# Two graph layers with attention: where sums, products, key rows, weights and fetches are done

## The diff under test

- The column sum of the first layer's result moves from GpSimd to VectorE.
- The query is computed by one F32 product for each chunk; the halves, VectorE's subtraction and the split of the query weights go (`HALVES = 0`).
- The key of each edge as a row on all partitions comes from memory by a broadcast DMA for four tiles at a time; the TensorE product that made it goes.
- The second layer's weights are loaded in the attention, one load every four tiles.
- 60 of the 80 own-row fetches stay in the sort; 20 are issued in the attention, one at every other tile.
- The source tables are built at step 95 of their job (before 84), the destination tables at step 86 (before 94).
- GpSimd starts its gathers in the attention without waiting for the clearing of buffers, except the own rows.

```diff
-        HIST, SCAN, BASE, NODES, RANK, ROWS_AT, LAST = 0, 18, 22, 24, 27, {js: 84, jd: 94}, 4 + 48 + 104
+        HIST, SCAN, BASE, NODES, RANK, ROWS_AT, LAST = 0, 18, 22, 24, 27, {js: 95, jd: 86}, 4 + 48 + 96
...
                 g.dma_start(cut_d.rearrange("(t e) -> t e", t=T), cut_rows[:, :]).then_inc(cut_out, 16)
-                for t in range(T):
+                g.dma_start(keys_d[:, :], wide[:, 0, :]).then_inc(keys_out, 16)
+                for t in range(OWN_FIRST):
                     g.indirect_dma_start(s.own_row[:, t:t + 1], None, filler_d,
...
                         dve.wait_ge(js.rows_turned, 1)
+                        dve.wait_ge(keys_out, 16)
...
             def _(pool):
                 g = nc.gpsimd
-                pool.wait_ge(cleared, 1)
...
+                    if (x := at(0)) and x.num % 2 == 0 and x.num // 2 < T - OWN_FIRST:
+                        t = OWN_FIRST + x.num // 2
+                        g.indirect_dma_start(s.own_row[:, t:t + 1], None, filler_d,
...
-                        pool.wait_ge(summed, x.num)
-                        g.tensor_tensor(acc[0][:, :], acc[0][:, :], x1[u][:, :], ALU.add).then_inc(summed, 1)
...
+            @block.sync
+            def _(sp):
+                def body(at):
+                    if (x := at(3)) and x.num % NEXT == 0:
+                        k, m = x.num // NEXT, x.num // NEXT % 2
+                        if k >= 2:
+                            sp.wait_ge(group_ready, NEXT * (k - 1))
+                        sp.dma_start(keys[m][:, :, :], keys_d[x.num:x.num + NEXT, :].rearrange("(a t) e -> a t e", a=1)
+                                     .to_broadcast([SLOTS, NEXT, SLOTS])).then_inc(keys_in[m], 16)
+                        if 2 <= k < 2 + len(w.loads):
+                            w.loads[k - 2](sp)
...
+                def in_whole(x, chunks):
+                    for k in chunks:
+                        last = t_.matmul(q_p[0:SLOTS, 0:D], whole[x.num % 2][:, (k - HALVES) * SLOTS:(k + 1 - HALVES) * SLOTS],
+                                         s.wq_whole[:, k - HALVES, :], start=(k == 0), stop=(k == KC - 1))
+                    return last
...
-                        pe.wait_ge(lo_ready, x.num + 1)
+                        pe.wait_ge(turned_kept, x.num + 1)
                         pe.wait_ge(prod_ready, x.num)
-                        query(x, (0, 1))
+                        if HALVES:
+                            pe.wait_ge(lo_ready, x.num + 1)
+                            in_halves(x)
+                        else:
+                            in_whole(x, (0, 1))
...
-                        pe.wait_ge(group_ready, x.num)
-                        t_.matmul(keys_p[0:SLOTS, 0:SLOTS], column(s.key, x).to_broadcast([SLOTS, SLOTS]),
-                                  c.ident[0:SLOTS, 0:SLOTS], start=True, stop=True).then_inc(keys_ready, 1)
-                        query(x, (2, 3)).then_inc(q_ready, 1)
+                        in_whole(x, range(HALVES or 2, KC)).then_inc(q_ready, 1)
...
-                        a.copy(hi[x.num % 2][:, :], turned_p[:, 0:KC * SLOTS]).then_inc(hi_ready, 1)
+                        if HALVES:
+                            a.copy(hi[x.num % 2][:, :], turned_p[:, 0:cols]).then_inc(hi_ready, 1)
+                        a.copy(whole[x.num % 2][:, :], turned_p[:, cols:KC * SLOTS]).then_inc(turned_kept, 1)
...
-                    if x := at(1):
+                    if HALVES and (x := at(1)):
                         dve.wait_ge(hi_ready, x.num + 1)
...
                         v.tensor_tensor(acc[1][:, :], acc[1][:, :], sq_p[0:SLOTS, 0:D], ALU.add).then_inc(summed_sq, 1)
+                        dve.wait_ge(summed, x.num)
+                        v.tensor_tensor(acc[0][:, :], acc[0][:, :], x1[x.num % R][:, :], ALU.add).then_inc(summed, 1)
...
-                        v.tensor_scalar(group[x.num % R][:, :], keys_p[0:SLOTS, 0:SLOTS], column(s.key, x), None,
+                        v.tensor_scalar(group[x.num % R][:, :], keys[m][:, x.num % NEXT, :], column(s.key, x), None,
                                         ALU.is_equal).then_inc(group_ready, 1)
...
             @block.sync
             def _(sp):
-                w.load(sp)
-
```

More of the change, by code:

```diff
@@ L31 @@
 M = 256
+HALVES = 0
+OWN_FIRST = 60
+NEXT = 4
 GROUP = 5
@@ L221, with __init__ @@
 class SplitWeights:
-    def __init__(self, nc, semaphores, name, hi, lo, w_d, col, raw, scale=1.0):
+    def __init__(self, nc, semaphores, name, hi, lo, w_d, col, raw):
         self.nc, self.from_d = nc, w_d.rearrange("(k p) n -> p k n", p=128)[:, :, col:col + D]
-        self.hi, self.lo, self.raw, self.scale = hi, lo, raw, scale
+        self.hi, self.lo = hi, lo
+        self.raw = raw
         self.loaded, self.high, self.split = (semaphores.take(f"{name}_{m}") for m in ("loaded", "high", "split"))
@@ L234, in act @@
         act.wait_ge(self.loaded, 16)
-        self.nc.scalar.mul(self.hi[:, :, :], self.raw[:, :, :], self.scale).then_inc(self.high, 1)
+        self.nc.scalar.copy(self.hi[:, :, :], self.raw[:, :, :]).then_inc(self.high, 1)
     def dve(self, dve):
         dve.wait_ge(self.high, 1)
-        self.nc.vector.scalar_tensor_tensor(self.lo[:, :, :], self.raw[:, :, :], self.scale,
-                                            self.hi[:, :, :].bitcast(F32), ALU.mult, ALU.subtract) \
-            .then_inc(self.split, 1)
+        self.nc.vector.tensor_tensor(self.lo[:, :, :], self.raw[:, :, :], self.hi[:, :, :].bitcast(F32),
+                                     ALU.subtract).then_inc(self.split, 1)
     def pe(self, pe):
@@ L260, in unrolled, with source_tables @@
         body(lambda k: Tile(period, 0, s + k, ring) if 0 <= s + k < T else None)
-def source_tables(nc, ctx):
+def source_tables(nc, ctx, n):
     o = Buffers()
@@ L273, in source_tables @@
     o.cut = keep("cut", [128, E], BF16)
-    o.wq_hi, o.wq_lo = keep("wq_hi", [128, KC, D], F32R), keep("wq_lo", [128, KC, D], F32R)
+    o.filler_at = keep("filler_at", [SLOTS, T], I32)
+    o.wq_hi, o.wq_lo, o.wq_whole = n.w_hi, n.w_lo, keep("wq_whole", [128, KC - HALVES, D])
     return o
@@ L289, in __init__ @@
         self.tmp, self.tmp2 = own("tmp", [ROWS, T]), own("tmp2", [ROWS, T])
-        self.tmp_i = own("tmp_i", [SLOTS, T], I32)
+        self.tmp_i = own("tmp_i", [SLOTS, T], I32) if which else None
         self.rows = own("rows", [T, ROWS + 2, 2], I32)
@@ L303, in __init__, with sort_and_project @@
         self.scattered, self.rows_in = c.pool_dma(f"{tag}_scattered"), c.pool_dma(f"{tag}_rows_in")
-def sort_and_project(nc, ctx, c, s, d, x_d, w_d, src_d, dst_d, kv_d, pairs_d, filler_d, cut_d):
+def sort_and_project(nc, ctx, c, s, d, x_d, w_d, src_d, dst_d, kv_d, pairs_d, filler_d, cut_d,
+                     keys_d):
     SPAN = GROUP * ROWS
@@ L332, in sort_and_project @@
         running = sb("running", [128, T * T + 1])
-        wq = SplitWeights(nc, semaphores, "wq", s.wq_hi, s.wq_lo, w_d, 0,
-                                 running[:, 1:KC * D + 1].rearrange("p (k n) -> p k n", k=KC), DH ** -0.5)
+        wq_raw = running[:, 1:KC * D + 1].rearrange("p (k n) -> p k n", k=KC)
+        wq_in, wq_high, wq_scaled, wq_split = (sem(m) for m in ("wq_in", "wq_high", "wq_scaled", "wq_split"))
         X = 3
@@ L365, in sort_and_project @@
         keys_in = ring(3, sem, "keys_in")
-        pads_out, filler_out, filler_in, cut_out, cut_in = (c.pool_dma(f"a_{m}") for m in (
-            "pads_out", "filler_out", "filler_in", "cut_out", "cut_in"))
+        pads_out, filler_out, filler_in, cut_out, cut_in, keys_out = (c.pool_dma(f"a_{m}") for m in (
+            "pads_out", "filler_out", "filler_in", "cut_out", "cut_in", "keys_out"))
         near, far = sb("near", [T, ROWS + 2]), sb("far", [T, ROWS + 2])
@@ L391, in _ @@
                 wv.load(sp)
-                wq.load(sp)
+                sp.dma_start(wq_raw, w_d.rearrange("(k p) n -> p k n", p=128)[:, :, 0:D]).then_inc(wq_in, 16)
                 def key_rows():
@@ L471, in _ @@
                 g.dma_start(s.cut[0:H, :], cut_d.rearrange("(a e) -> a e", a=1).to_broadcast([H, E])).then_inc(cut_in, 16)
-                pool.wait_ge(filler_in, 16 * T)
+                pool.wait_ge(filler_in, 16 * OWN_FIRST)
                 pool.wait_ge(cut_in, 16)
@@ L582, in sorting @@
                         if n == WQ_AT + 4:
-                            wq.act(act)
+                            act.wait_ge(wq_in, 16)
+                            if HALVES:
+                                a.mul(s.wq_hi[:, 0:HALVES, :], wq_raw[:, 0:HALVES, :], DH ** -0.5).then_inc(wq_high, 1)
+                            a.mul(s.wq_whole[:, :, :], wq_raw[:, HALVES:KC, :], DH ** -0.5) \
+                                .then_inc(wq_scaled, 1)
                         for j in jobs:
@@ L781, in source_rows @@
                         dve.wait_ge(j.rows_turned, 1)
-                        for i, table in enumerate((s.key, s.near_end, s.end, s.src_row, s.dst_row, filler_at)):
```

(83 more changed lines are left out.)

9 lines of the change are left out of this document (4 added, 5 removed).

## The program it belongs to

```python
q, k, v = jnp.split(x @ W, [512, 1024], axis=-1)
q = (q * 64 ** -0.5).reshape(n, 8, 64)
qs, ks, vs = q[src], k[dest], v[dest]
aw = jnp.einsum('ehf,ehf->eh', qs, ks)
m = jax.ops.segment_max(aw, src, num_segments=n)
e = jnp.exp(aw - m[src])
alpha = e / jax.ops.segment_sum(e, src, num_segments=n)[src]
out = jax.ops.segment_sum(alpha[:, :, None] * vs, src, num_segments=n)
x = _layernorm(x + out.reshape(n, 512))
# layer two: batchnorm (so column sums of x and x*x), edge means,
# convolution, attention with random features, batchnorm, layernorm
```

## Where the time went without the edit

| what | value |
|---|---|
| median of three runs | 1898.1 us (1891.61 to 1898.76) |
| profiled execution, its own time | 1900.01 us |
| profiled execution, span | 1898.2 us |
| first stage (projection and sort) | until about 643 us |
| attention | about 643 to 1190 us |
| gather and sum by destination | about 1190 to 1344 us |
| column sum on GpSimd, mean of one (900 to 1200 us) | 1291 ns |
| the 1x8 product of VectorE, mean of one (same stretch) | 888 ns |
| VectorE busy in 900 to 1000 us | 91.32 us |
| TensorE busy in the same stretch | 81.72 us |
| GpSimd busy in the same stretch | 83.08 us |
| ScalarE busy in the same stretch | 72.85 us |

### One profiled run, no edit

The page is one execution under the profiler, slowest core; times in us unless marked ns, Lnnn a source line. Parts: engine busy times, 40 slices in busy tenths (PEclk is TensorE's granted clock), DMA queues, the critical chain, the costliest instruction groups (busy, mean ns, idle before and its releaser), DMA issues. The chain is left out here.

```text
span 1898.2 us, 25810 instructions
## 1 busy us (share of the span) xinstructions
PE 1602.2 (84%) x7407; PEld 1147.3 (60%) x7407; DVE 1201.9 (63%) x2747; ACT 845.7 (45%) x2119; POOL 1100.7 (58%) x982
## 2 busy tenths in 40 slices
PE   6999999279999688888888888479779999997887
PEld 4778778167888555555555555357536777774222
DVE  4656565152222289999999998346435676676886
ACT  2232223011111167777777776334224444443775
POOL 0047887777777378888888886557003222223970
PEclk9999999689999899999999999689868999998997
DMA  4355446234444466666666664599303333332997
GB/s 138 114 157 130 103 114 160 49 84 116 133 128 128 125 195 192 195 193 197 197 195 193 193 195 146 172 316 373 144 2 106 116 116 112 117 114 86 295 292 223
DMA packets 146632, 301.73 MB, mean 159 GB/s; under 512 B 41098, under 2 KB 41114, under 8 KB 146484
## 3 DMA queue, kind: packets, MB, share of 16 engines
q0 software_dynamic: 61760, 137.51, 24.9%
q1 hardware_dynamic: 73572, 142.09, 24.3%
q10 hardware_dynamic: 11160, 20.48, 3.6%
HBM read 204.58 MB, written 102.95 MB: 162 GB/s over the span
## 5 line engine op out<-in xcount | busy, mean ns | idle before, releaser
L1700 POOL DMA_INDIRECT v_total<-group_sums,d_sum_row x80 | 86.3, 1079 | 271.4 <-PE v_turned_p L1748 198.1
L624 ACT COPY a_kv<-a_k_p 125x512 f32<-125x512 f32 x80 | 46.9, 586 | 433.6 <-PE a_k_p L253 433.6
L852 DVE TENSOR_TENSOR a_lo<-a_turned_p,a_hi 128x500 fp32r<-128x500 f32 x80 | 54.2, 677 | 208.0 <-ACT a_hi L629 208.0
L458 POOL DMA_INDIRECT nodes_without_edges<-node_i,a_empty_at x80 | 98.1, 1226 | 141.7 <-issue 141.7
L251 PE MATMUL b_q_p<-s_wq_hi,b_hi 128*126 128x512 f32 x320 | 141.1, 441 | 0.4 <-DVE b_qk L1122 0.4
L251 PE MATMUL a_v_p<-a_wv_hi,a_hi 128*125 128x512 f32 x320 | 136.7, 427 | 0.0
L251 PE MATMUL a_k_p<-a_wk_hi,a_hi 128*125 128x512 f32 x320 | 130.8, 409 | 3.7 <-DVE a_lo L852 1.8
L251 PE MATMUL v_conv_p<-n_w_hi,v_hi 128*125 128x512 f32 x320 | 132.1, 413 | 1.7 <-DVE y L1801 1.3
L252 PE MATMUL a_k_p<-a_wk_lo,a_hi 128*125 128x512 f32 x320 | 128.1, 400 | 0.0
L253 PE MATMUL a_k_p<-a_wk_hi,a_lo 128*125 128x512 f32 x320 | 128.0, 400 | 0.0
L253 PE MATMUL b_q_p<-s_wq_hi,b_lo 128*126 128x512 f32 x320 | 127.9, 400 | 0.0
(11 more groups left out here) (359 smaller groups left out, 4644.4 us busy)
## 6 DMA issues: line engine op xcount, KB each, us to landing
key_value_rows<-a_kv SPq DMA_DIRECT2D x80, 448.0 KB
group_sums<-g_total SPq DMA_DIRECT2D x80, 252.0 KB
a_xn<-in_x SPq DMA_DIRECT2D x80, 224.0 KB
v_x<-x_rows SPq DMA_DIRECT2D x80, 224.0 KB
f_x<-x_rows SPq DMA_DIRECT2D x80, 224.0 KB
out<-y ACTq DMA_DIRECT2D x40, 448.0 KB
a_keys<-in_src SPq DMA_DIRECT2D x16, 312.5 KB, 4.1
a_keys<-in_dst SPq DMA_DIRECT2D x16, 312.5 KB, 3.9
```

Source lines behind the costliest of these rows:

```text
L458: g.indirect_dma_start(filler_d, bass.IndirectOffsetOnAxis(empty_at[:, t:t + 1].bitcast(U32), 0), c.node_i[:, t:t + 1], None, bounds_check ...
L852: v.tensor_tensor(lo[x.num % 2][:, :], turned_p[:, 0:KC * ROWS], hi[x.num % 2][:, :].bitcast(F32), ALU.subtract).then_inc(lo_ready, 1)
L1700: g.indirect_dma_start(total[p][:, :], None, sums_d, bass.IndirectOffsetOnAxis(s.sum_row[:, x.num:x.num + 1], 0), bounds_check=T * SLOTS - ...
```

## Timing with the edit

Faster: a run takes 4.4% less time than it did.

The changed kernel takes 1812.25 us (median of four runs, 1808.38 to 1818.58), the kernel before 1898.43 us in the same series. The ratio is 0.9556 with a 95% interval of 0.9518 to 0.9593: 86 us faster. The profiled execution of the changed kernel has a span of 1812.3 us, that of before 1898.2 us.

The account below looks back on a forecast made before the run. Each stage had its own limit: VectorE's source-pair wait, then GpSimd's tail; the attention's 6.5 to 6.75 us cycle; the gather stage's DMA. Gains of 40 + 4 + 2 + 12 = 58 us gave 1840 us, range 1814 to 1862.

Parts of the forecast that it names:

- The query in F32: Attention, TensorE: four F32 chunks add 0.93 us a tile; on VectorE the low-half subtraction of 0.68 us goes.
- First stage: Projection and sort: reading source pairs 11 steps later removes 40 us or more of VectorE's wait; stage ends near 603, not 643.
- the tail: End of first stage: GpSimd's 60 own-row fetches end near 598; with landing, cut table and key rows the stage ends near 603.
- Attention: 80 tiles at 6.65 us: cycle stays at 6.5 to 6.75 us, gaining 0 to 5 us besides GpSimd's earlier start.
- the earlier start: Start of the attention: GpSimd's first gathers no longer wait for the clearing of buffers, 4 us gained.
- The price of the product: Attention, VectorE: the 1x8 product falls from 0.96 us to some 0.15, as GpSimd's column sum no longer runs beside it.
- the wait for the scores: Attention: scores come later from TensorE, so VectorE waits for them before its scans; no separate size given.
- TensorE's side: Attention: F32 chunks cost about 0.93 us against 0.70; four add 0.93, the key broadcast taken away gives 0.25 back.
- Gather stage: Gather stage with DMA at 0.96 and 344 GB/s: moving 5.3 MB of weights into the attention gains 12 us.
- The other side: Attention: F32 products and added sum both lengthen the query-to-probability loop; cycle 7.5 us, 68 us lost, 1908 us; slower overall 0.03.

## Looking back

### Why the prediction held, and where it did not

The main cause of the measured 86 us is that the column sum left GpSimd, whose own instructions had set the attention's pace: from 700 to 1140 us of the kernel before, GpSimd waited for no other engine (365.3 us busy, 74.5 us in gaps between its own instructions), and the column sum, three gathers, a scatter and those gaps filled the 6.63 us of a tile. Moved alone in the kernel before, the sum made the attention 53.2 us shorter and the kernel took 1855.3 us instead of about 1896. Put back alone in the changed kernel, it made 1890.8 us of 1812.3. The query in F32 gives 14 us of this back. Two more causes stand beside it: VectorE's wait for the source tables, whose return made 1846.5 us and which is worth about as much as the attention gained in the end, and the load of the second layer's weights in the gather stage, whose return made 1835.4 us.

- **Total.** Forecast 1840 us, 1814 to 1862; measured 1812.3. The direction was right; the gain was 86 us, not 58, and the time fell 1.7 us below the low end of the range, less than its runs differ (1808.4 to 1818.6). Most of the missing 28 us is the attention, whose limit the prediction had wrong.
- **First stage, forecast -40 us, measured -30.7.** The mechanism was right: VectorE's wait of 43.8 us for the source tables went and the projections ended 43 us earlier. That GpSimd's fetches then set the end was forecast too; with all 80 of them in the sort the stage was 25.1 us longer. Kernels with the same first stage ended it at 608.6 and 609.1 us, so the gain is 31 to 35 us. Mis-sized was the tail: I had the fetches end near 598 and the stage at 603. They ended at 600.1, and landing, the cut table and the change of block took 12 us more, not 5.
- **Attention, forecast 4 us for the earlier start and 0 to 5 us for the rest, measured -32.3.** The earlier start gave 3.4 us (17.5 us from the stage's beginning to its first scores, then 14.1). The rest is the step that failed. I set what VectorE's 1x8 product of probability and mass would free against TensorE's dearer query, as if both stood on one loop that made the 6.65 us, and had the cycle stay at 6.5 to 6.75 us. GpSimd's part in the pace was left out: it was called below the cycle in the changed kernel, and the kernel before was not looked at for it. There the rest of the engines needed less, 5.83 us in the tile ahead of GpSimd's first column sum, and the product ran long (0.96 us for 0.15) because it ended only with the sum. Without the sum GpSimd waits, and VectorE's loop with TensorE sets 6.26 us. The price of the product was right, and the wait for the scores came, 0.65 us. TensorE's side was too dear as well: forecast +0.68 us a tile, measured +0.42 from the first product of the query to the instruction behind its last. An F32 chunk takes 0.90 us, not 0.93, the pairs of chunks in halves took 1.48 and 1.57, not 1.40, and the key broadcast took 0.14 by starts, not 0.25.
- **Counted along VectorE by starts**, a tile loses 0.78 us by the product, 0.59 by the subtraction, 0.28 by the wait before the next score product and 0.07 by the comparison; the added sum takes 0.60 and the wait for the scores 0.73. That is 0.39 us less in the two tiles compared, and 0.37 in the mean.
- **The query in F32, forecast about neutral, measured as a loss.** With three F32R products a chunk again, the changed kernel took 1797.8 us, 14 us less, and its attention 17 us less. The forecast had the two sides of it, longer on TensorE and shorter on VectorE. It is the longer side that ends last: waiting for the turned scores costs VectorE 0.14 us more by starts than the subtraction did, and the 1x8 product comes another 0.17 us later behind ScalarE, which waits for TensorE. The kernel before with nothing but the sum moved had its attention 21 us shorter than the changed kernel, with halves and with key rows made on TensorE: neither the F32 query nor the key rows by DMA is part of the gain.
- **Gather stage, forecast -12 us, measured -18.0.** Mechanism right, size low: with the loads back it took 143.2 us instead of 124.2. The forecast's own figures, 5.3 MB at 344 GB/s, give 15.4 us, not 12. Measured were 19.0 us for the 5.3 MB, 279 GB/s; the loads seem to fall into the start of the stage, where 292 GB/s were moved.
- **The other side.** I had the cycle rise to 7.5 us if the F32 products and the added sum both lengthened one loop. With both in place it was 6.26. It rose to 7.70 only with the sum back on GpSimd beside the fetches, where GpSimd was busy or in its gaps for 29.5 of each 30.8 us.

### What to carry to other kernels

Ask of every engine whether it ever waits for another. Here the one that set the pace was busy 83% of the time and VectorE 91%, but only the first had nothing in its idle time but the gaps between its own instructions. When an instruction on one engine takes six times what its size asks for, look at what a neighbour does in those same microseconds: it can be the place where one engine falls into step with the other. Taking work over from the engine that sets the pace can pay even for the busiest one. And when a long wait is removed, look for the next engine that ends last: here the later tables were worth 6 us without the shifted fetches and 31 us with them.

### What the runs showed of the hardware

- A sum of two 126x512 tiles on GpSimd held up VectorE for its length, but only in some instructions. A 1x8 product with both inputs in on-chip memory took 0.96 us beside it and 0.15 without; a 126x126 comparison that reads its input from on-chip memory took 1.17 us beside it and 0.28 without. The same comparison read from TensorE's output bank took 0.35 us on average in the kernel before, where it ran beside the first 0.14 us of the sum. But there it had begun 0.21 us before the sum, and the held one 0.21 us behind its beginning, so whether it was the place of its input or the order that left it open to this is not shown. The Trainium skill, "SBUF — State Buffer", section "Who interferes with whom", says that VectorE shares a pair of ports with GpSimd, that an instruction with two inputs there contends with a GpSimd instruction that reads there, that a scalar comparison can in its two-port mode, and that the loser waits for the whole instruction. The traces agree: both held instructions ended within 0.1 us of GpSimd's sum. That the comparison ran in such a mode was not measured by itself. One kind of case is not explained: a product whose record begins 0.63 us before the sum took 1.93 us and also ended with it; GpSimd was issuing a scatter when it began.
- A 128x512 product in F32 cost 0.90 us by starts, against 0.23 us for one in F32R, both at a granted clock of 1.00. So three F32R products, 0.70 us, were cheaper than one in F32.
- Loads of 5.3 MB beside the attention's gathers raised the DMA's share from 0.72 to 0.93 and left the cycle at 6.26 us. Where the cycle was 5.96 us without them, it was 6.1 us on average with these loads and 20 fetches.
- GpSimd left 0.30 us between two indirect DMA instructions, each 1.0 to 1.4 us long, also where it waited for no other engine, so five instructions with 5.5 us of busy time filled 6.63 us.
- The gather of key and value rows by GpSimd took 1.10 us before and 1.36 us in the changed kernel (means from 900 to 1000 us). In the kernel before it was part of what set the cycle, in the changed kernel it was not; why it got longer stays open.
